# A graph network kernel: node block 0 resident instead of block 4, and both resident blocks first in every product

### Which function is being tuned?

```python
edge_index = jnp.stack([src, dst])
h = relu(layernorm(x));  x = x + smooth(h)          # three times: segment_sum(h[row] * norm, col)
h = relu(layernorm(x));  x = x + sage(h)            # segment_sum(h[src] * weight, dst), two 64x64 matrices
h = relu(layernorm(x));  x = x + gated_cheb(h)      # K = 3: two products with the normalised weights
h = relu(layernorm(x));  x = x + edge_attention(h)  # softmax over the edges of each node, 4 heads
```

### Which lines change?

Block 0 takes the place of block 4 in the second resident area; its counts are loaded at the start of the first product, and blocks 2, 3, 4 and 5 are streamed from the third product on. The order of every product from the third on is 0, 1, 2, 3, 4, 5, 6. In the first product blocks 1 to 4 are streamed. The early part of the second product reads the resident block 0 and streams sources 4n to 19 of blocks 1 to 4 (before: blocks 0 to 3). The orders and the PSUM banks of the parts taken ahead are exchanged to suit.

```diff
--- before.py
+++ after.py
@@ -48,18 +48,18 @@
 NPROP = 6
 PIECE = 5
 PIECES = T // PIECE
-KEPT = (1, 4)
-STREAMED = (0, 2, 3, 5)
-FIRST_STREAMED = (0, 1, 2, 3)
+KEPT = (1, 0)
+STREAMED = (2, 3, 4, 5)
+FIRST_STREAMED = (1, 2, 3, 4)
 SECOND_ORDER = (5, 6, 4, 0, 1, 2, 3)
-SECOND_STREAMED = (0, 1, 2, 3)
-THIRD_ORDER = (4, 0, 1, 2, 3, 5, 6)
+SECOND_STREAMED = (1, 2, 3, 4)
+THIRD_ORDER = (0, 1, 2, 3, 4, 5, 6)
 SLOT_OF = (4, 2, 3, 0, 1)
 EARLY, MIDDLE, TAILS = -1, -2, -3
-MIDDLE_ORDER = (0, 1, 2, 3, 5)
-TAILS_ORDER = (5, 0, 1, 2, 3)
-TAILS_SLOTS = (4, 0, 1, 2, 3)
-THIRD_BANKS = {5: 7, 0: 1, 4: 6, 1: 0, 2: 3, 3: 4, 6: 5}
+MIDDLE_ORDER = (4, 1, 2, 3, 5)
+TAILS_ORDER = (5, 1, 4, 2, 3)
+TAILS_SLOTS = (4, 1, 0, 2, 3)
+THIRD_BANKS = {5: 7, 1: 1, 4: 6, 2: 0, 3: 3, 0: 4, 6: 5}
 KEPT_OUT = T - 2
 SLOTS = 18
 ROOTS_BEHIND = 4 * (T // 4 - 2) + 2
@@ -325,7 +325,7 @@
     def stages():
 
         extra = [(EARLY, n) for n in SECOND_STREAMED] + [(MIDDLE, n) for n in MIDDLE_ORDER]
-        extra = {(0, KEPT[1]): extra, (1, SECOND_ORDER[-1]): [(TAILS, n) for n in TAILS_ORDER]}
+        extra = {(0, NC - 3): extra, (1, SECOND_ORDER[-1]): [(TAILS, n) for n in TAILS_ORDER]}
         return [stage for block in all_blocks() for stage in [block] + extra.get(block, [])]
 
     def source_order(prop, n):
@@ -333,7 +333,7 @@
         if prop == EARLY:
             return tuple(range(4 * n, 4 * (NC - 2)))
         if prop == MIDDLE:
-            return tuple(range(4 * n if n == KEPT[1] else 4 * (NC - 2), T - 1))
+            return tuple(range(4 * (NC - 2), T - 1))
         if prop == 1 and n < NC - 1:
             return (T - 1,)
         if prop == TAILS:
@@ -368,7 +368,7 @@
         if prop == 0 and n == NC - 2:
             return None
         if prop in (MIDDLE, 1, TAILS):
-            return {NC - 2: PIECES - 1, NC - 1: None, KEPT[1]: None}.get(n, n)
+            return {NC - 2: PIECES - 1, NC - 1: None, KEPT[1]: None, NC - 3: 0}.get(n, n)
         if prop == 2 and n in STREAMED:
             return TAILS_SLOTS[((PIECES - 1) * STREAMED.index(n) + q) % PIECES]
         if prop >= 2:
@@ -489,7 +489,6 @@
                     if prop == 0 and n < NC - 2:
                         tiles_stored(tiles_of(n).stop - 1)
                     if n in KEPT and prop in loads_of(n) and prop == 0:
-                        sp.wait_ge(xs_ready, NC)
                         keep(dram, n, range(PIECES - 1))
                     if (prop, n) == (2, NC - 2):
                         sp.wait_ge(kept_out_stored, 16)
@@ -501,14 +500,14 @@
                         keep_weights(KEPT[0], range(3, PIECES))
                     if (prop, n) in ((2, 2), (2, 3)):
                         keep_weights(KEPT[1], range(2 * n - 4, 2 * n - 2))
-                    if (prop, n) == (0, KEPT[1]):
+                    if (prop, n) == (0, NC - 3):
                         for m in SECOND_STREAMED:
                             stream(dram, EARLY, m)
                         for m in MIDDLE_ORDER[:-1]:
                             stream(dram, MIDDLE, m)
                         sp.wait_ge(c_stored[1], 16 * PAIRS)
                         sp.wait_ge(tile_used, 2)
-                        keep(dram, n, (PIECES - 1,))
+                        keep(dram, KEPT[1], (PIECES - 1,))
                         tiles_stored(KEPT_OUT - 1)
                         stream(dram, MIDDLE, NC - 2)
                     if (prop, n) == (1, SECOND_ORDER[-1]):
@@ -1322,14 +1321,15 @@
                 sources = source_order(EARLY, n)
                 for i, s in enumerate(sources):
                     q = s // PIECE
-                    if s == sources[0] or s % PIECE == 0:
+                    if n != KEPT[1] and (s == sources[0] or s % PIECE == 0):
                         pe.wait_ge(piece_landed[q], 16 * loaded[EARLY, n, q][0] + 16)
                     pe.wait_ge(xs_ready, NC + s * P // BANK + 1)
                     at = s % 2 * D
                     sums = banks[at:at + D, 2 + n if n else 0].rearrange("p (j c) -> p j c", c=P)
-                    ins = nc.tensor.matmul(sums, xs[:, 1, s], ring[:, q, :, s % PIECE], start=n == 0 and i < 2, stop=True,
+                    rows = resident[1][q] if n == KEPT[1] else ring[:, q]
+                    ins = nc.tensor.matmul(sums, xs[:, 1, s], rows[:, :, s % PIECE], start=n == 0 and i < 2, stop=True,
                                            skip_group_check=True)
-                    if s == last_of_piece(EARLY, n, q)[1]:
+                    if n != KEPT[1] and s == last_of_piece(EARLY, n, q)[1]:
                         ins.then_inc(piece_used[q], 1)
 
             def second_source(n, s, rows):
@@ -1429,10 +1429,8 @@
                 pe.wait_ge(consts_set, 2)
                 sources = source_order(2, n)
                 for i, s in enumerate(sources):
-                    if s < 4 * n and s % 4 == 0:
+                    if s < 4 * (NC - 2) and s % 4 == 0:
                         pe.wait_ge(xs_ready, 2 * NC + SECOND_ORDER.index(s // 4) + 1)
-                    elif s == 4 * n:
-                        pe.wait_ge(xs_ready, 2 * NC + SECOND_ORDER.index(n) + 1)
                     ins = third_source(g, n, s, resident[1][s // PIECE][:, :, s % PIECE], start=i < 2)
                 ins.then_inc(sums_ready, 1)
 
@@ -1504,9 +1502,9 @@
                             ins = second_beside(n, s, rows_for(s))
                             if (prop, n, s // PIECE) in released and last_of_piece(prop, n, s // PIECE) == (True, s):
                                 ins.then_inc(piece_used[s // PIECE], 1)
-                    if (prop, n) == (0, KEPT[1]):
+                    if (prop, n) == (0, NC - 3):
                         by_nodes(g)
-                        for m in SECOND_STREAMED:
+                        for m in (KEPT[1], *SECOND_STREAMED):
                             second_early(m)
                         first_by_tiles()
                         by_nodes(NC - 2)
```

### What did one profiled run look like?

How to read it: one execution, slowest core, us unless ns; L and a number is a source line. 1 busy time by engine, 2 the same in 40 slices (tenths; PEclk the granted TensorE clock), 3 DMA queues, 4 the chain that set the end, 5 groups by cost and what they waited for, 6 DMA issues and landing times. The chain is left out here.

```text
span 2348.5 us, 39784 instructions
## 1 busy us (share of the span) xinstructions
PE 1321.7 (56%) x12540; PEld 746.0 (32%) x12540; DVE 1704.6 (73%) x4271; ACT 616.7 (26%) x1672; POOL 1566.4 (67%) x1193
## 2 busy tenths in 40 slices
PE   3233332332323333223325775388899989999998
PEld 3222222222222222222221222243344443333334
DVE  8999999999999999999991000123231269999996
ACT  0000000013132332313111011210010238777774
POOL 2888888888888888888887877700000048888885
PEclk9999999999999999999998897699999989999997
DMA  6666666556666666665449999789997875333332
GB/s 221 192 188 168 182 184 192 115 112 168 200 166 196 168 168 172 171 210 121 112 113 325 310 374 298 249 309 367 391 380 269 322 214 153 108 107 105 105 107 56
DMA packets 250070, 473.87 MB, mean 202 GB/s; under 512 B 130597, under 2 KB 139980, under 8 KB 240108
## 3 DMA queue, kind: packets, MB, share of 16 engines
q1 hardware_dynamic: 109996, 221.22, 27.6%
q10 hardware_dynamic: 25488, 245.78, 26.2%
q0 software_dynamic: 114480, 5.67, 12.5%
HBM read 304.68 MB, written 167.91 MB: 201 GB/s over the span
## 5 line engine op out<-in xcount | busy, mean ns | idle before, releaser
L1545 POOL DMA_INDIRECT table<-held x782 | 1217.3, 1557 | 299.9 <-issue 270.2
L837 DVE SCALAR_TENSOR_TENSOR resident<-banks,ring,resident 128x128 bf16<-128x128 f32 (+9 forms) x790 | 694.6, 948 | 0.0
L1216 PE MATMUL banks<-ring,resident 128*128 128x6 bf16 x4290 | 127.0, 167 | 802.2 <-DVE held L854 802.2
L1746 DVE TENSOR_TENSOR resident<-resident,banks 128x1024 f32<-128x1024 f32 (+1 forms) x350 | 366.0, 1085 | 27.4 <-POOL resident L1815 20.1
L1216 PEld LDWEIGHTS banks<-ring,resident 128*128 128x128 bf16 x4290 | 120.4, 104 | 815.1 <-DVE held L854 815.1
L571 ACT ACTIVATE held<-held 128x128 f32<-128x128 f32 x575 | 171.9, 301 | 769.1 <-DMA weights_dram<-held 736.9
L1815 POOL TENSOR_SCALAR resident<-resident 128x1024 f32<-128x1024 f32 (+1 forms) x350 | 320.2, 933 | 76.2 <-ACT resident L1713 76.1
L1713 ACT ACTIVATE resident<-banks 128x1024 f32<-128x1024 f32 (+1 forms) x350 | 302.1, 914 | 92.6 <-PE banks L1838 92.5
L1480 PE MATMUL banks<-ring,scaled 128*64 128x512 f32 x970 | 254.0, 629 | 58.6 <-DMA ring<-counts_dram 49.7
L1599 POOL DMA_DIRECT2D parts_dram<-scaled x7 | 5.4, 778 | 360.8 <-DVE scaled L1066 360.6
L1164 PE MATMUL banks<-ident,held 128*128 128x128 f32 x790 | 187.5, 424 | 2.1 <-DVE held L816 2.1
(11 more groups left out here) (246 smaller groups left out, 1545.4 us busy)
## 6 DMA issues: line engine op xcount, KB each, us to landing
table<-acc ACTq DMA_DIRECT2D x100, 800.0 KB
held<-table ACTq DMA_DIRECT2D x24, 3200.0 KB
ring<-weights_dram SPq DMA_DIRECT2D x60, 1280.0 KB, 9.5
ring<-counts_dram SPq DMA_DIRECT2D x51, 1280.0 KB, 16.1
counts_dram<-c_tile ACTq DMA_DIRECT2D x25, 1600.0 KB, 5.5
weights_dram<-held ACTq DMA_DIRECT2D x25, 1600.0 KB
c_tile<-counts_dram SPq DMA_DIRECT2D x150, 256.0 KB, 2.7
table<-held POOLq DMA_INDIRECT x782
```

The costliest lines, as they stand in the source:

```text
L837: ins = nc.vector.scalar_tensor_tensor(equal[b][:, OWN_AT[j]:OWN_AT[j + 1]], key_row[b][:, 0:(j + 1) * P], keys[:, bass.ds(g * G + j, 1)], ...
L1216: nc.tensor.matmul(sums, equal[b][:, at:at + P], parts_g[:, b, j, :], start=False, stop=True, skip_group_check=True)
L1545: nc.gpsimd.indirect_dma_start(out=table, out_offset=bass.IndirectOffsetOnAxis(ap=cell[:, slot, j:j + 1], axis=0), in_=amount[:, slot, j, ...
L1746: ins = nc.vector.tensor_tensor(att[:, j, pairs[f], 0:W], att[:, j, pairs[f], 0:W], times, ALU.mult)
```

### What were the times without the change?

| what | before |
|---|---|
| time, median of 3 | 2349.96 us |
| profiled execution | 2350.24 us, span 2348.5 us |
| TensorE, matmul | 1321.7 us busy (56%) |
| VectorE | 1704.6 us busy (73%) |
| GpSimd | 1566.4 us busy (67%) |
| read from HBM, written | 304.68 MB, 167.91 MB |

### What happened to the run time?

Run time went up by 0.86%.

| | before | after |
|---|---|---|
| time, median of 5 | 2348.31 us | 2369.90 us |
| all five | 2343.58 to 2350.42 | 2363.09 to 2371.74 |
| ratio, 95% interval | | 1.0086 [1.0066, 1.0106] |
| profiled execution | 2350.24 us, span 2348.5 | 2370.63 us, span 2368.9 |
| read from HBM | 304.68 MB | 300.49 MB |

The kernel became about 20 us slower (0.86% by the ratio); the forecast was 2345.5 us with a range up to 2355. The 4.2 MB that it was to save were saved, and the time was lost elsewhere.

What follows compares the result with a forecast made beforehand. From the third product on, the DMA stream of 1280 KB pieces and TensorE alternate as the limit; before that the scatter sets the end. Terms: -6.5 + 0.5 + 4.5 - 3 = -4.5 us, 2345.5 us, between 2337 and 2355.

Steps and rivals of the forecast that it cites:

- The fourth product begins on loaded weights: Fourth product's start: with block 0 resident, most of the 7.0 us before its first matmul goes; -6.5 us.
- The third product's end hardly moves: Third product's end: 16 pieces of counts and four of weights must still come before its last block; +0.5 us.
- The stall in the row of four streamed blocks: Fourth, fifth and sixth products: TensorE waits for streamed pieces some 3, 1 and 0.5 us; together +4.5 us.
- The scatter gains 3 us: Scatter, while counts are read: 4.2 MB less streamed gives -2 us, better order of loads another -1 us.
- The strongest way to the other side: Three products stall 5 us each in their streamed stretch, scatter gains nothing: +9 us, 2359 us; slower overall had 0.17.

### Why was the prediction wrong?

The main cause: with blocks 0 and 1 resident side by side, the ring (five slots in SBUF that the streamed pieces of 1280 KB go through) is full while TensorE works on both, and in the fifth and the sixth product DMA stands still for about 20 us on end. Then it has four streamed blocks in a row to bring, and in the sixth product, where GpSimd's small transfers run beside them, there are no 20 us to spare: this product alone took 21.5 us more, and only 4.9 with the small transfers moved behind it; the fifth took 4.1 us more. The fourth product took 8.9 us more, because its DMA was full even before the change, so that most of the lead gained at its start could not be kept. Together the three lost 34.5 us, and only 13.0 us had been gained ahead of them. With the old pair of resident weights (1, 4) put back and all else of the change left in, the kernel took 2351.50 us beside 2351.53 of before; with the new pair alone in the kernel before it took 2368.00 us.

- **The fourth product begins on loaded weights, -6.5 us.** Right in kind, too small, and not kept. Between the post-processing steps of the third product's block 5 and block 6 there were 17.2 us before and are 5.3 us now: -11.9 us. I counted the 7.0 us from the moment at which the last inputs were there, as if the block could not start sooner. But sources are taken in order, so with its weights at hand the block starts on the first ones before the last inputs are there: all 8.9 us in which TensorE stood idle are gone. The rest is pace: behind the idle time the first ten matmuls took 5.35 us, at a granted clock of 0.50; in the kernel after, with no idle time before them, ten such matmuls took 2.5 us at 1.00. What I left out is that DMA was full in this product. The weights of its last tile had landed only 6.9 us before they were read, so a lead of 11.9 us could at best have become 6.9.
- **The third product's end hardly moves, +0.5 us.** Nearly so, and somewhat dearer: from the last scatter to the step in its block 6 it took 120.4 us, before 118.7, and over all traces some 2 us more with the changed counts side than with the old one.
- **The stall in the row of four streamed blocks, 3 + 1 + 0.5 us.** This is the step that failed: the mechanism was named and its size was wrong, 8.9 + 4.1 + 21.5 us measured, the most of it in the sixth product, for which I had put 0.5. I worked out each stall from fifteen pieces at 3.3 us against TensorE's pace, as if nothing else used the DMA.
  - In the sixth product GpSimd places attention's rows by 36 transfers of 64 KB, 24 of them in this stretch. I put them at nothing. Beside them DMA, full both times, moved 313 GB/s in all instead of 399; with the placements moved behind the stream, the sixth product lost 4.9 us and not 21.5. In sum: in the kernel before DMA stands still for some 8 us of the stretch's 80.9, so it has about 73 us of work. A pause of 20.6 us at the two resident blocks makes that 93 us, and 4 us more pass behind its end while TensorE finishes the last piece: an estimate of 97 to 98 us, against 102.3 and 99.2 measured with this pair of resident blocks.
  - In the fourth product DMA has next to no pause, some 3 us. Counted from the step in block 6 of the third product, the weights of the last tile landed after 86.2 us in the kernel before and TensorE read them after 93.1. With the 11.9 us gained it would read them after 81.2: that is 5.0 us of waiting, even if DMA does as well as before. DMA did worse by 4.2 us (90.4), and the two make 9.2 of 8.9 measured. These weights, 1600 KB, queue behind the row of pieces, and I left them out of the sum.
  - In the fifth product nothing else runs, and 4.1 us against 1 is the error of the estimate itself. From the issue into the first free slot (1770.45 us) to the landing of the fifteenth piece (1825.55) it took 55.1 us and not 49.7: the fifteenth was issued after 41.4 us and then took 13.7 to land, behind the pieces before it. Here DMA has 88 - 66 = 22 us to spare (twenty pieces at 3.3 us against TensorE's 88) and stands still for nearly as long, in one pause (its busy share was 0.57 from 1750 to 1800 us). Before, it stood still for some 17 us of this product too, in several shorter pauses, and TensorE never waited.
- **The scatter gains 3 us.** Not shown. The last scatter ended at 1525.2, 1527.0, 1525.5 and 1527.9 us in four traces with the changed counts side and at 1527.8, 1528.2 and 1525.4 us in three with the old one; the spread within a side is as large as the gain. GpSimd waited 20.2 us for its own DMA where it had been 23.6, but the kernel with the changed counts side alone was no faster than before, 1.001 [0.9995, 1.0024].
- **The strongest way to the other side**, three stalls of 5 us and no gain of the scatter, pointed the right way and was priced too low: 2359 us against 2369.90. Its even stalls miss that the sixth product holds most of the loss.

The Trainium skill says under "DMA: Bandwidth & Descriptors", in "Queues, rings and completion order", that each DMA engine takes turns between the queues that have work for it, a packet at a time. The trace agrees so far as it shows: while the stream keeps DMA full, GpSimd's transfers on their own queue get 21.9% of the engines' time, and all that is moved falls from 399 GB/s to 313. The same page of the Trainium skill, in "Bandwidth", puts a 64 KB transfer at 138 GB/s, a third of the peak. Behind the stream, in the run with late placements, 130 GB/s were moved between 1941 and 1956 us, but at a DMA share of 0.52: 7.8 us of engine time for 1.94 MB, 4.0 us per MB. That is half as much again as the stream's 2.6 us per MB, where a third of the peak would make it about three times as much, an estimate from the figure in the Trainium skill. So the small transfers are slow for their bytes by themselves too, but by less than that row says, and for this kernel the measured price holds.

What stays open: whether the sixth product's placements would be as dear from another queue, and whether resident blocks such as (0, 3), apart and with block 0 first, would keep what the full DMA of the fourth product leaves of the 11.9 us (at most 6.9) without the stalls. Neither was tried. In every run with stalls the two resident blocks stood side by side, so no run tells what a long row of streamed blocks costs without a long pause before it. And some 5 us of the sixth product's 102.3 are not accounted for.

### What carries over to other kernels?

A resident block in a stream is also time for the stream to get ahead: where two stand side by side the ring fills and DMA idles through the second. Standing apart, as blocks 1 and 4, they cost nothing here. Before moving one, make a budget for every stage, all bytes that DMA has to move in it (small transfers at their own price) against the compute time; the idle time that a full ring causes comes out of that difference, and what goes beyond it is lost. The same budget says whether an earlier start can be kept: in a stage whose DMA is full, only as much as its last bytes land ahead of their use. And what can start on resident data can gain more than the wait read at its start, if its inputs are taken in the order in which they become ready.

### What did the runs show of the hardware?

Small transfers cost a busy DMA far more than their bytes. The 24 placements that fall into the sixth product's stretch are 1.6 MB, little more than one piece of the stream (4.0 us at its 396 GB/s), and cost 13 to 17 us. They took 7.6 us of engine time, and the stream's own packets took 3.2 us per MB beside them and 2.6 without.

From 0 to 300 us the granted clock of TensorE was recorded in two ways that made no difference. A line gives the window and its length, the busy us of PE, PEld, DVE, ACT and POOL with the number of instructions, the granted clock, DMA's share and GB/s; kernel before and then kernel after:

```profile
0.00:300.00 300.00, 92.56 (x1511) 80.83 (x1511) 279.56 (x812) 0.02 (x1) 216.97 (x151) 1.00 0.67 194
```

```profile
0.00:300.00 300.00, 90.51 (x1511) 79.08 (x1511) 279.99 (x812) 0.02 (x1) 217.40 (x151) 0.54 0.66 194
```

At 1.00 (2.4 GHz) and at 0.54 (close to 1.2 GHz) the same 1511 matmuls took about the same time, and the 790 transposes of the scatter's stage had a median of 421 ns in both. Runs of the kernel after took 2370.63 us with a mean clock of 0.701 and 2369.90 us with 0.963. The mean clock of a run is no explanation of its time here; only a difference in the durations themselves would be. There is one at the start of the fourth product: after 8.9 us without work the kernel before ran ten matmuls in 5.35 us at a granted clock of 0.50, close to 1.2 GHz, and the kernel after, without the idle time, ten such matmuls in 2.5 us at 1.00.
